# The row chains behind projection and feed-forward are cut into pieces and run between the heads of the next round's attention

## The edit

The two chains are no longer written out at the end of their round. They become a list of short functions: seven for the chain of p (t1 to t7), four for the chain of f (ta, the two statistics pieces, tb). The list is filled at the start of the next round and one function is emitted after every head in `attn_half`; what is left is emitted before the projection and before the feed-forward. There is one round more. The squares go to ry (float32) and no longer to sq2 (bfloat16), which the Q and K statistics use as well. The feed-forward eviction moves from VectorE (scale and bias in one instruction) to ScalarE (scale alone), and VectorE adds the bias in ta.

```diff
-NR = NT + 4
+NR = NT + 5
@@ attn_half
                     if hh >= 2:
                         stage_av(aa, hh - 2)
+                drain_chain(1)
@@
-        def full_ln(tile, src_sb, dst_sb, L, eps, vpre_sem, vpre):
...
+        pending_chain = []
+
+        def drain_chain(n=None):
+            k = len(pending_chain) if n is None else min(n, len(pending_chain))
+            for _ in range(k):
+                pending_chain.pop(0)()
+
+        def ln_stats_thunks(src_sb, L, epscol, pre_waits, x1b_gates):
+            def t1():
+                for eng, sem, val in pre_waits:
+                    W(eng, sem, val())
+                W("scalar", "sDV", G["sqf"])
+                G["rysq"] = INC("scalar", "sAC", lambda e: e.activation(
+                    out=ry.ap(), in_=src_sb.ap(), func=AF.Square))
+                for fn in x1b_gates:
+                    fn()
+                INC("vector", "sDV", lambda e: e.tensor_reduce(
+                    out=L[:, 0:1], in_=src_sb.ap(), axis=AX.X, op=ALU.add))
+
+            def t2():
+                W("vector", "sAC", G["rysq"])
+                G["sqf"] = INC("vector", "sDV", lambda e: e.tensor_reduce(
+                    out=L[:, 1:2], in_=ry.ap(), axis=AX.X, op=ALU.add))
...
+                G["lnch"] = FDV()
+                G["rsv"] = rstd_chain(L, 4, 5, epscol)
+            return [t1, t2]
+
+        def make_pc_chain(p):
...
+            def t3():
+                W("vector", "sAC", G["rsv"])
+                vAC_x1[p] = INC("vector", "sDV", lambda e: e.tensor_scalar(
+                    out=x1b[p % 2].ap(), in0=src.ap(), scalar1=L[:, 2:3],
+                    scalar2=L[:, 5:6], op0=ALU.subtract, op1=ALU.mult))
+
+            def t4():
+                W("scalar", "sDV", vAC_x1[p])
+                W("scalar", "sDV", G["sqf"])
+                G["rysq"] = INC("scalar", "sAC", lambda e: e.activation(
+                    out=ry.ap(), in_=x1b[p % 2].ap(), func=AF.Square))
+                W("vector", "sAC", G["rysq"])
+                G["sqf"] = INC("vector", "sDV", lambda e: e.tensor_reduce(
+                    out=L[:, 12:13], in_=ry.ap(), axis=AX.X, op=ALU.add))
...
+                G["rsv"] = rstd_chain(L, 12, 13, 1)
+
+            def t5():
+                W("vector", "sAC", G["rsv"])
...
+            def t6():
...
+            def t7():
...
+            return th + [t3, t4, t5, t6, t7]
+
+        def make_fc_chain(f):
+            def ta():
+                W("vector", "sAC", vAC_y0_d[f])
+                OP("vector", lambda e: e.tensor_add(
+                    hb[f % 2].ap(), hb[f % 2].ap(), fbrep.ap()))
+                vPL_h1_d[f] = INC("vector", "sDV", lambda e: e.tensor_add(
+                    hb[f % 2].ap(), hb[f % 2].ap(), x1b[f % 2].ap()))
...
+            def tb():
+                W("vector", "sAC", G["rsv"])
...
+            return [ta] + th + [tb]
@@ start of a round
+            pc = r - 4 if "proj" not in _skip else -1
+            fc = r - 5 if "ffn" not in _skip else -1
+            if 0 <= pc < NT:
+                pending_chain.extend(make_pc_chain(pc))
+            if 0 <= fc < NT:
+                pending_chain.extend(make_fc_chain(fc))
@@ before the projection, and again before the feed-forward
+            drain_chain()
@@ behind the feed-forward matmuls
-                W("vector", "sPE", vPE_ffn)
-                W("vector", "sDV", vDV_fsc[f])
-                vDV_y = INC("vector", "sDV", lambda e, f=f, L2=L2:
-                            e.scalar_tensor_tensor(
-                                out=hb[f % 2].ap(), in0=big1.ap(),
-                                scalar=L2[:, 11:12], in1=fbrep.ap(),
-                                op0=ALU.mult, op1=ALU.add))
-                G["big1"], G["big1k"] = vDV_y, "sDV"
...
+                W("scalar", "sPE", vPE_ffn)
+                W("scalar", "sDV", vDV_fsc[f])
+                W("scalar", "sDV", vAC_x1[f])
+                vAC_y0 = INC("scalar", "sAC", lambda e, f=f, L2=L2:
+                             e.activation(out=hb[f % 2].ap(), in_=big1.ap(),
+                                          func=AF.Copy,
+                                          scale=L2[:, 11:12]))
+                vAC_y0_d[f] = vAC_y0
+                G["big1"], G["big1k"] = vAC_y0, "sAC"
```

More of the change, by code:

```diff
@@ L167, in build_nc @@
         W, OP, INC = S_.W, S_.OP, S_.INC
-        G = {"ptev": ("sDV", 0), "sqr": 0,
+        G = {"ptev": ("sDV", 0), "sqr": 0, "sqf": 0, "rysq": 0, "rsv": 0,
              "big0": 0, "big0k": "sDV", "big1": 0, "big1k": "sDV"}
@@ L309, in build_nc @@
         vS_xres, vPE_xtr_d, vAC_out_d, vPL_h1_d, sO_d = {}, {}, {}, {}, {}
+        vDV_h0_d, vAC_y0_d = {}, {}
         vPE_qtr_d, vPE_ktr_d, vDV_nq, vDV_nk = {}, {}, {}, {}
@@ new lines, in build_nc @@
+        pending_chain = []
[18 more added lines that the diff above has]
+                    out=L[:, 1:2], in_=ry.ap(), axis=AX.X, op=ALU.add))
+                OP("vector", lambda e: e.tensor_single_scalar(
+                    out=L[:, 2:3], in_=L[:, 0:1], scalar=1.0 / E, op=ALU.mult))
+                OP("vector", lambda e: e.tensor_single_scalar(
+                    out=L[:, 3:4], in_=L[:, 1:2], scalar=1.0 / E, op=ALU.mult))
+                OP("vector", lambda e: e.tensor_mul(
+                    L[:, 4:5], L[:, 2:3], L[:, 2:3]))
+                INC("vector", "sDV", lambda e: e.tensor_sub(
+                    L[:, 4:5], L[:, 3:4], L[:, 4:5]))
+                G["lnch"] = FDV()
+                G["rsv"] = rstd_chain(L, 4, 5, epscol)
+            return [t1, t2]
@@ new lines, in make_pc_chain @@
+        def make_pc_chain(p):
+            L = lar[p % 2].ap()
+            src = hb[p % 2]
+            th = ln_stats_thunks(
+                src, L, 0,
+                pre_waits=[("scalar", "sDV", lambda p=p: vDV_h0_d[p])],
+                x1b_gates=[
+                    lambda p=p: W("vector", "sDV", vPL_h1_d.get(p - 2, 0)),
+                    lambda p=p: W("vector", "sO", sO_d.get(p - 2, 0))])
+            def t3():
[11 more added lines that the diff above has]
+                    out=L[:, 12:13], in_=ry.ap(), axis=AX.X, op=ALU.add))
+                OP("vector", lambda e: e.tensor_reduce(
+                    out=L[:, 7:8], in_=x1b[p % 2].ap(), axis=AX.X, op=ALU.max,
+                    apply_absolute_value=True))
+                INC("vector", "sDV", lambda e: e.tensor_single_scalar(
+                    out=L[:, 12:13], in_=L[:, 12:13], scalar=1.0 / E,
+                    op=ALU.mult))
+                G["lnch"] = FDV()
+                G["rsv"] = rstd_chain(L, 12, 13, 1)
+            def t5():
+                W("vector", "sAC", G["rsv"])
+                OP("vector", lambda e: e.tensor_mul(
+                    L[:, 8:9], L[:, 7:8], L[:, 13:14]))
+                OP("vector", lambda e: e.tensor_single_scalar(
+                    out=L[:, 8:9], in_=L[:, 8:9], scalar=1e-5, op=ALU.max))
+                OP("vector", lambda e: e.reciprocal(
+                    out=L[:, 9:10], in_=L[:, 8:9]))
+                OP("vector", lambda e: e.tensor_mul(
+                    L[:, 10:11], L[:, 13:14], L[:, 9:10]))
+                OP("vector", lambda e: e.tensor_single_scalar(
+                    out=L[:, 10:11], in_=L[:, 10:11], scalar=127.0,
+                    op=ALU.mult))
+                W("vector", "sDV", vDV_wsr)
+                OP("vector", lambda e: e.tensor_mul(
+                    L[:, 11:12], L[:, 8:9], wsr.ap()))
+                INC("vector", "sDV", lambda e: e.tensor_single_scalar(
+                    out=L[:, 11:12], in_=L[:, 11:12], scalar=1.0 / 127,
+                    op=ALU.mult))
+                vDV_fsc[p] = FDV()
+            def t6():
+                OP("vector", lambda e: e.tensor_scalar(
+                    out=ry.ap(), in0=x1b[p % 2].ap(), scalar1=L[:, 10:11],
+                    scalar2=256.5, op0=ALU.mult, op1=ALU.add))
+                OP("vector", lambda e: e.tensor_copy(
+                    out=rci.ap(), in_=ry.ap()))
+                G["sqf"] = INC("vector", "sDV", lambda e: e.tensor_tensor(
+                    out=ry.ap(), in0=ry.ap(), in1=rci.ap(), op=ALU.subtract))
+            def t7():
+                OP("vector", lambda e: e.tensor_single_scalar(
+                    out=re1.ap(), in_=ry.ap(), scalar=1.0, op=ALU.is_ge))
+                OP("vector", lambda e: e.tensor_single_scalar(
+                    out=re0.ap(), in_=ry.ap(), scalar=0.0, op=ALU.is_ge))
+                OP("vector", lambda e: e.scalar_tensor_tensor(
+                    out=ry.ap(), in0=rci.ap(), scalar=257.0, in1=re1.ap(),
+                    op0=ALU.subtract, op1=ALU.add))
+                G["sqf"] = vDV_q8[p] = INC(
+                    "vector", "sDV", lambda e: e.tensor_tensor(
+                        out=q8tm[p % 2].ap(), in0=ry.ap(), in1=re0.ap(),
+                        op=ALU.add))
+            return th + [t3, t4, t5, t6, t7]
@@ new lines, in make_fc_chain @@
+        def make_fc_chain(f):
+            L2 = lar[f % 2].ap()
```

(20 more changed lines are left out.)

## The computation

```python
qkv = (x @ W_qkv + b_qkv).reshape(b, s, 3, H, D).transpose(2, 0, 3, 1, 4)
q = _layernorm(q, q_gamma, q_beta)          # over D = 64
k = _layernorm(k, k_gamma, k_beta)
scores = jnp.einsum('bhqd,bhkd->bhqk', q, k) / math.sqrt(D)
masked = (col > row) | (row - col >= 512)
attn = softmax(where(masked, -inf, scores)); out = attn @ v
x = _layernorm(x + (out @ W_out + b_out))               # h0 -> x1
x_norm = x * rsqrt(mean(x**2) + 1e-6)
scale = 127.0 / clip(max|x_norm|, 1e-5)
x_q = clip(round(x_norm * scale), -128, 127) / scale
x = _layernorm(x + (einsum('bsd,od->bso', x_q, w_deq) + bias))
```

## Baseline

| what | value |
|---|---|
| time, median of 3 runs | 1919.61 us (1919.14 to 1919.99) |
| the profiled execution | 1925.86 us, span of its slowest core 1924.1 us |
| spans of the 8 cores | 1911.0 to 1924.1 us |
| mean granted TensorE clock | 0.659 (cores 0 to 3), 0.650 (cores 4 to 7) |
| busy: TensorE / weight load | 841.1 us (44%) / 433.9 us (23%) |
| busy: VectorE / ScalarE / GpSimd | 961.0 us (50%) / 387.2 us (20%) / 331.1 us (17%) |
| chain that ended last | VectorE 41%, TensorE 32%, issue 12%, ScalarE 6% |

### Its profile

How to read it: one execution, slowest core, us unless ns; L and a number is a source line. 1 busy time by engine, 2 the same in 40 slices (tenths; PEclk the granted TensorE clock), 3 DMA queues, 4 the chain that set the end, 5 groups by cost and what they waited for, 6 DMA issues and landing times.

```text
span 1924.1 us, 20776 instructions; the slowest of 8 cores (1911.0 to 1924.1 us)
## 1 busy us (share of the span) xinstructions
PE 841.1 (44%) x5048; PEld 433.9 (23%) x5096; DVE 961.0 (50%) x1985; ACT 387.2 (20%) x833; POOL 331.1 (17%) x281
## 2 busy tenths in 40 slices
PE   0145354453626346263534616455462634552731
PEld 0012121121213123131312304133131312231410
DVE  2126545546465554645554464554546555455345
ACT  0001222121213122121312213122221312231311
POOL 0000111111204022130402204021220402240400
PEclk9997676665665666567566655656556566656565
DMA  9320000000000000000000000000000000000000
GB/s 158 86 61 6 1 6 6 1 6 22 6 22 1 6 22 7 22 6 22 1 6 23 6 22 6 22 1 6 22 6 22 1 0 23 1 23 1 23 22 22
DMA packets 11805, 35.09 MB, mean 18 GB/s; under 512 B 1322, under 2 KB 1450, under 8 KB 11690
## 3 DMA queue, kind: packets, MB, share of 16 engines
q0 software_dynamic: 4480, 12.59, 4.2%
q1 hardware_dynamic: 7210, 21.17, 3.2%
HBM read 37.97 MB, written 8.39 MB: 24 GB/s over the span
## 4 chain that ended last, share of the span: by engine, by line
DVE 41%; PE 32%; issue 12%; ACT 6%; DMA 3%; POOL 2%; DVEq 2%; another core or an unknown queue 2%; ACTq 1%; POOLq 0%; SPq 0%
PE big L330 8%; PE ptp L186 6%; PE big L696 4%; PE big L723 3%; PE avp L475 3%; DMA rci<-w 2%; DVE zzb L348 2%; DVE lar L533 2%; DVE arena L358 2%; POOL probs L449 2%; DVE lar L530 2%; DVE arena L350 2%; DVEq L48 2%; DVE probsT L196 2%
## 5 line engine op out<-in xcount | busy, mean ns | idle before, releaser
L449 POOL TENSOR_TENSOR probs<-probs,mask4s 128x640 bf16<-128x640 bf16 (+4 forms) x256 | 318.2, 1243 | 1332.1 <-ACT probs L443 1314.8
L330 PE MATMUL big<-wqkvb,xfm 128*128 128x512 bf16 x737 | 220.7, 465 | 347.1 <-DVE vtm L592 316.5
L186 PE MATMUL ptp<-idents,probs 128*128 128x128 bf16 x1120 | 160.7, 302 | 204.7 <-DVE probsT L196 80.5
L330 PEld LDWEIGHTS big<-wqkvb,xfm 128*128 128x128 bf16 x768 | 85.9, 116 | 472.7 <-issue 432.4
L196 DVE COPY probsT<-ptp 128x640 bf16<-128x640 bf16 (+4 forms) x256 | 115.2, 450 | 111.2 <-PE ptp L186 96.8
L186 PEld LDWEIGHTS ptp<-idents,probs 128*128 128x128 bf16 x1120 | 100.3, 130 | 291.1 <-issue 290.6
L443 ACT ACTIVATE probs<-big,negC 128x640 bf16<-128x640 f32 (+4 forms) x128 | 93.1, 728 | 220.6 <-DVE fence L172 200.3
L475 PE MATMUL avp<-vtm,probsT 128*128 128x65 bf16 x1120 | 108.4, 243 | 39.6 <-ACT araw L488 26.3
L348 DVE CAST zzb<-big 128x1024 bf16<-128x1024 f32 x32 | 39.2, 1225 | 171.0 <-PE big L337 170.8
L696 PE MATMUL big<-woutb,afm 128*128 128x512 bf16 x240 | 85.5, 518 | 69.2 <-DVE afm L196 69.2
L443 ACT ACTIVATE probs<-scp,negC 128x640 bf16<-128x640 f32 (+4 forms) x128 | 93.2, 728 | 71.2 <-DVE fence L172 40.8
(11 more groups left out here) (117 smaller groups left out, 1179.5 us busy)
## 6 DMA issues: line engine op xcount, KB each, us to landing
xres<-x SPq DMA_DIRECT2D x16, 512.0 KB, 4.4
out<-x1b SPq DMA_DIRECT2D x16, 512.0 KB, 2.9
wqkvb<-wqkv POOLq DMA_DIRECT2D x1, 6144.0 KB, 43.2
rci<-w SPq DMA_DIRECT2D x16, 256.0 KB, 2.8
xbf<-x POOLq DMA_DIRECT2D x16, 256.0 KB, 4.0
woutb<-wout POOLq DMA_DIRECT2D x1, 2048.0 KB, 55.5
mask4s<-mask SPq DMA_DIRECT2D x1, 160.0 KB
idents<-ident SPq DMA_DIRECT2D x1, 32.0 KB
```

Source lines behind the costliest of these rows:

```text
L186: fn = lambda e, src=src, c=c: e.transpose(ptb[:, c * 128:(c + 1) * 128], src, ident.ap())
L330: OP("tensor", lambda e, l=lhs, r=rhs, ps=ps, kk=kk: e.matmul(ps, l, r, start=(kk == 0), stop=False))
L449: e.tensor_mul(pb[:, 0:w], pb[:, 0:w], mask4.ap()[:, moff:moff + w]))
```

## Measured

The edit saved 3.9% of the run time.

The changed kernel takes 1845.45 us (median of 8 runs, 1844.34 to 1850.35), beside 1919.67 us for the kernel before (median of 8 runs). The ratio is 0.9614, 95% interval 0.9604 to 0.9625: 74 us faster, 3.9%. The profiled execution has a span of 1844.0 us on its slowest core, which is core 1; before it was core 6 with 1924.1 us. In that execution of the kernel before, cores 4 to 7 had a lower granted clock (0.647 to 0.650) than cores 0 to 3 (0.659) and took longer, so stages are compared on core 0 throughout, whose spans are 1911.0 and 1837.5 us, 73.5 us apart.

A forecast was written before the change was run, and what follows sets the result against it. It took VectorE, running two row chains alone at each round's end, as the bound. Per round 24.6 - 12.6 - 3.5 = 8.5 us, over 14 rounds about 120 us: 1800 us, between 1735 and 1875.

The forecast's parts named there:

- The end of the round: From the feed-forward eviction to the Q wave: 32.2 us would shrink to about 7.5, saving 24.6 us per round.
- The second half of the heads: Heads after the K cast: 4.9 us of pieces meet about 0.5 us of slack a head, adding 3.5 us a round.
- The last two pieces of the first half run beside the K wave: End of the first half: the last two pieces lie beside the K wave, in which VectorE idled before the change.
- The first half, heads 0 to 7, from the Q cast to the K cast: First half of attention: 19.3 us becomes 9.4 + 21.5 + 1 = 32, so 12.6 us more a round.
- The way to slower: In attention: in-order VectorE starves the heads, no overlap; 26.4 us added against 24.6 saved, about 1955 us; slower overall 0.12.
- bias add: In the moved chains: the bias add, now separate from the eviction, costs VectorE 1.3 us.
- The last rounds: Last two rounds, without attention: unchanged but for some 3 us of added bias adds and handovers.

## Review

### Why the prediction was right in direction and too high in size

The kernel became 74 us faster (1919.67 to 1845.45 us, ratio 0.9614). The main cause is the placing of the two row chains, cut into pieces between the heads of the next round instead of standing whole at the end of their own: with the placing alone undone the kernel took 1939.0 us. The forecast was 1800 us, 120 us faster, with a range of 1735 to 1875. It put the gain at 8.5 us a round over 14 rounds; measured were 5.4 (113.3 to 107.9 us, mean of the nine steady rounds, core 0, as all stage times here).

- **The end of the round: 24.6 us saved, it said.** Right: the time from the feed-forward eviction to the next Q cast (VectorE's copy of the Q projection out of PSUM, behind which the heads begin) fell from 38.1 to 12.9 us, 25.2 us less.
- **The second half of the heads, behind the same copy for K: 3.5 us more.** Right: 3.3 us (40.3 to 43.5, the difference taken before rounding).
- **The last two pieces of the first half run beside the K wave** (the K projection's matmuls, for which VectorE used to wait)**.** Right, and more than half of the gain hangs on it. With no piece behind heads 6 and 7, so that these two ran behind heads 8 and 9, the kernel took 1903.09 us; VectorE's idle time in front of the Q and K casts went from 99.0 back to 165.2 us.
- **The first half, heads 0 to 7, from the Q cast to the K cast: 12.6 us more.** This is the term that was mis-sized: 16.7 us (28.8 to 45.4), 4.1 us a round too little. (Its sum also takes 21.5 us of pieces where its own text has 21; with 21 it gives 12.1.) Its pieces were costed at the durations that they have when VectorE runs alone: 0.69 us for the int16 cast and the second compare, 1.23 for the residual add, 0.16 for small products. Between the heads GpSimd multiplies by the mask, and these instructions, when they start under a multiply, end only behind it: mostly 1.70, 1.69, 2.23 and 0.93 us, about 3.9 us a round and 54.0 us over the kernel, with none in the kernel before. That is the size of the 46 us by which the gain fell short: of the 4.1 us the other terms gave back 1.0, and 3.1 us over 14 rounds are 43 us.
- **That the multiply is the cause is shown from both sides.** With it left out for heads 0 to 7 the stretched time is 0, the first half takes 41.4 us and the kernel 1789.24 us, 56 us less. The same omission saves only 17 us in the kernel before, so 39 us of the 56 come with the new placing; the first half is then 13.6 us longer than in the kernel before with the same omission (27.8 us). By this comparison 3.1 of the 4.1 us are held instructions, by their durations 3.9; what the difference is was not tested. With a second multiply behind each of these, which no other engine waits for, the stretched time is 88.5 us, 34.5 more, and the kernel takes 1878.07 us, 33 more, of which about 4.6 lie in a round without pieces.
- **The way to slower: pieces that starve the heads, about 1955 us.** It did not happen. The pieces did run beside the K wave: in the steady rounds VectorE's idle time in front of the K cast went from between 4.5 and 6.2 us to 0.1. TensorE does wait longer, but for VectorE, which is busy: its idle time in front of the transposes that was ended by VectorE's copies out of PSUM went from 80.5 to 280.9 us.
- **Parts beside the placing** (bias add apart, eviction on ScalarE): with the chains back at the end they cost 19 us over the kernel, 1.2 us a round behind the eviction. The forecast had the bias add at 1.3. What they cost inside the new placing was not measured by itself.
- **The last rounds:** about 3 us more was forecast; from the 14th eviction to the end it is 93.7 us before and 95.5 after, 1.8 more.

The Trainium skill, "SBUF — State Buffer", section "SBUF: two separate sides", says that VectorE and GpSimd share one pair of SBUF ports under an exclusive lock: a VectorE instruction in a two-port mode, or with two SBUF inputs against a GpSimd instruction that reads SBUF, and a GpSimd instruction block each other for a whole instruction. The durations here agree: held were the cast (0.69 us alone), the compare (0.69) and instructions with two SBUF inputs. That cast and compare run in a two-port mode is not shown; they take 0.69 us for 1024 columns, where the cast out of PSUM takes 1.23. That lock as such is the page's; the runs show only who waits for whom and for how long.

### What to carry to other kernels

Work that is moved into a busy stretch has to be costed with the neighbours that it gets there: ask which other engine is active, and whether an instruction of the moved kind has ever run beside it in the trace. On an engine that runs in program order, a move gains the idle time that it fills (here the 4.5 to 6.2 us a round in front of the copy of K, and slack between the heads), not what it takes off the place where it stood: 25.2 us a round went there, and 5.4 were gained. Put the pieces in front of such a wait: two heads later, most of the gain was gone (1903.09 us). Undo the placing alone, because a change that also moves an eviction and splits an add hides what these parts cost, here 19 us.

### What the runs showed of the hardware

- Some VectorE instructions that start under a GpSimd multiply (128x640 bf16, 1.39 us alone) are held to its end: here those with two SBUF inputs, the f32 to int16 cast and the compare. The records, in the changed kernel:

```profile
1100.23 1.39 POOL L450 TENSOR_TENSOR probs<-probs,mask4s 128x640 bf16<-128x640 bf16 x1 [4.93 <-ACT probs L444]
1100.70 0.93 DVE L608 TENSOR_TENSOR lar<-lar,wsr 128x1 f32<-128x1 f32 x1
...
1109.47 1.44 POOL L450 TENSOR_TENSOR probs<-probs,mask4s 128x640 bf16<-128x640 bf16 x1 [3.67 <-ACT probs L444]
1109.77 1.69 DVE L627 TENSOR_SCALAR re<-ry 128x1024 bf16<-128x1024 f32 x1
```

  The product of two 128x1 columns starts at 1100.70 and ends at 1101.63, the multiply at 1101.62. The compare ends 0.55 us behind its multiply (1111.46, 1110.91), the residual add at 1008.35 ends 1.08 us behind its own (1010.58, 1009.50). In all three cases that is the instruction's own duration (0.16, 0.69 and 1.23 us) less 0.14 or 0.15 us. In keeping with that, of the 25 one-column products at L553 that began under a multiply, the 14 with at most 0.12 us of the multiply left were not lengthened, and the 11 with 0.46 us or more were.
- It works both ways: the multiply that starts at 1007.53 under the bias add lasts 1.97 us instead of 1.39; it ends 1.25 us behind the bias add.
- Not held, though they began under a multiply, were PSUM to SBUF copies (84 of the 192 probsT copies of 640 columns began under one; all took 0.49 us), reductions of one input (1.22 us) and one-column operations with a scalar (27 of the 32 at L549 began under one; all took 0.15 us).
